# Projecting the first two gathered blocks ahead of the next sums, with products of constants on TensorE before the first rows

### What does this kernel compute?

```python
seq = (x @ W_seq).reshape(N, H, DH)                    # N=2048, H=16, DH=32
score1 = jnp.einsum('nhd,d->hn', seq, a1)
score2 = jnp.einsum('nhd,d->hn', seq, a2)
scores = leaky_relu(score1[:, :, None] + score2[:, None, :], negative_slope=0.2)
scores = scores + (1.0 - adj)[None, :, :] * -65500.0   # adj: some 5 entries a row
attn = softmax(scores, axis=-1)
hidden = jnp.einsum('hij,jhd->ihd', attn, seq).reshape(N, D_IN)
x = layernorm(x + elu(hidden @ W_out + b_out))
```

### What was edited?

Two constants are added. With AT_ONCE = 2, blocks 0 and 1 are turned and projected right after their own sums, ahead of the sums of the next block; `turn_hidden(2)` stays ahead of the sums of block 4, and `project(2)` ahead of those of block 5. In VectorE's queue `finish(0)` and `finish(1)` move ahead of the wait for the next block's gathered rows; in ScalarE's queue bias and copy of blocks 0 and 1 move ahead of the next block's exponentials. The two products that open banks 6 and 7 move from block 1 to block 0. With IDLE = 22, TensorE runs 22 products of constants into bank 0, which are overwritten, at the end of the stage before.

```diff
+    AT_ONCE = 2
+    IDLE = 22
...
+            def keep_busy(k, n):
+
+                for _ in range(n):
+                    t.matmul(bank(k), identh[:], iota[:, 0:512], start=True, stop=True)
...
                 for k in (2, 3):
                     open_bank(k)
+                keep_busy(0, IDLE)
...
                     for b in range(NB):
-                        if b == 1:
-                            open_bank(6)
-                            open_bank(7)
-                        if b >= 2:
+                        if 1 <= b <= AT_ONCE:
+                            pe.wait_ge(e_hid, b)
+                            turn_hidden(b - 1)
+                            project(b - 1)
+                        if b >= AT_ONCE + 2:
                             pe.wait_ge(e_hid, b - 1)
                             turn_hidden(b - 2)
-                        if b >= 3:
+                        if b >= AT_ONCE + 3:
                             project(b - 3)
                         pe.wait_ge(e_own, b + 1)
                         pe.wait_ge(hot_made, b + 1)
+                        if b == 0:
+                            open_bank(6)
+                            open_bank(7)
...
                     for b in range(NB):
+                        if 1 <= b <= AT_ONCE:
+                            lay_bias(b - 1)
+                            copy_turned(b - 1)
...
-                        if b >= 2:
+                        if b >= AT_ONCE + 2:
                             copy_turned(b - 2)
...
-                        if b >= 2:
+                        if b >= AT_ONCE + 2:
                             lay_bias(b - 2)
...
                         one_hots(1)
+                    if b <= AT_ONCE:
+                        finish(b - 1)
                     dve.wait_ge(e_gather[b % GR], 16 * KE * (b // GR + (b % GR > 0)))
                     arguments(b, 0, KE)
...
                     weigh(b, 0, KE)
-                    finish(b - 1)
+                    if b > AT_ONCE:
+                        finish(b - 1)
```

### What did one profiled run look like?

How to read it: one execution, slowest core, us unless ns; L and a number is a source line. 1 busy time by engine, 2 the same in 40 slices (tenths; PEclk the granted TensorE clock), 3 DMA queues, 4 the chain that set the end, 5 groups by cost and what they waited for, 6 DMA issues and landing times.

```text
span 505.0 us, 5236 instructions
## 1 busy us (share of the span) xinstructions
PE 377.3 (75%) x1646; PEld 199.7 (40%) x1646; DVE 334.2 (66%) x879; ACT 193.1 (38%) x414; POOL 185.3 (37%) x208
## 2 busy tenths in 40 slices
PE   1761021216999999699799988937899999999961
PEld 1320000003545544345378866812444444444430
DVE  2983000004398756489677778576899999999683
ACT  4830000005646472132245543421124646465732
POOL 7777777720000001000000000047887778784000
PEclk9995555557999999899999999967899999999986
DMA  7994000002243459732191111146666565553062
GB/s 279 380 324 151 0 0 0 0 0 83 81 136 119 167 132 254 137 64 84 45 351 45 66 43 66 63 117 186 172 180 182 155 168 161 163 156 107 0 251 89
DMA packets 37062, 65.11 MB, mean 129 GB/s; under 512 B 17952, under 2 KB 19104, under 8 KB 34976
## 3 DMA queue, kind: packets, MB, share of 16 engines
q1 hardware_dynamic: 27936, 42.46, 25.8%
q0 software_dynamic: 9088, 22.20, 16.3%
HBM read 53.50 MB, written 8.52 MB: 123 GB/s over the span
## 4 chain that ended last, share of the span: by engine, by line
PE 38%; issue 26%; POOL 22%; DVE 8%; DMA 2%; ACT 2%; POOLq 0%; SPq 0%; DVEq 0%; ACTq 0%
POOL avals L492 15%; PE ps L890 11%; PE ps L817 11%; PE ps L784 10%; POOL adjT L576 5%; DMA arenaA<-in_x_dram,curi 2%; PE ps L647 1%; PE ps L773 1%; PE ps L609 1%; PE ps L808 1%; POOL stage L564 1%; PE ps L764 1%; DVE arenaC L1644 1%; DVE stats L1650 1%; DVE arenaA L1215 1%
## 5 line engine op out<-in xcount | busy, mean ns | idle before, releaser
L609 PE MATMUL ps<-arenaB,adjT 128*128 128x512 f16 x512 | 126.4, 401 | 49.6 <-issue 35.1
L576 POOL DMA_INDIRECT adjT<-seqtab,eidx x80 | 82.5, 1032 | 153.9 <-DMA seqtab<-scores 132.0
L609 PEld LDWEIGHTS ps<-arenaB,adjT 128*128 128x128 f16 x512 | 51.1, 102 | 118.8 <-issue 50.0
L890 PE MATMUL ps<-adjT,stage 128*128 128x512 f32 x160 | 80.1, 642 | 11.9 <-DVE adjT L1823 11.9
L492 POOL DMA_INDIRECT avals<-in_adj_dram,aidx x79 | 76.5, 968 | 23.9 <-issue 23.9
L1211 DVE TENSOR_TENSOR arenaA<-iota,halves 128x2048 f16<-128x2048 f16 x15 | 18.3, 1223 | 80.7 <-ACT halves L938 71.2
L947 ACT COPY adjT<-ps 128x1024 f16<-128x1024 f16 x22 | 21.3, 1014 | 110.2 <-remote 83.9
L784 PE MATMUL ps<-stage 128*128 128x272 f32 x256 | 61.5, 394 | 1.5 <-ACT stage L1033 1.5
L817 PE MATMUL ps<-adjT 128*128 128x512 f32 x128 | 59.5, 609 | 4.0 <-ACT adjT L1054 4.0
L1823 DVE TENSOR_TENSOR adjT<-adjT 128x512 f32<-128x512 f32 x80 | 53.8, 734 | 1.8 <-ACT adjT L1132 1.2
L784 PEld LDWEIGHTS ps<-stage 128*128 128x128 f32 x256 | 47.4, 190 | 10.8 <-ACT stage L1033 2.0
(11 more groups left out here) (256 smaller groups left out, 491.2 us busy)
## 6 DMA issues: line engine op xcount, KB each, us to landing
stage<-in_adj_dram SPq DMA_DIRECT2D x16, 1024.0 KB
arenaA<-in_x_dram SPq DMA_DIRECT2D x4, 1024.0 KB
seqtab<-arenaA SPq DMA_DIRECT2D x16, 256.0 KB, 2.0
out_dram<-arenaC SPq DMA_DIRECT2D x16, 256.0 KB, 2.6
arenaB<-in_x_dram SPq DMA_DIRECT2D x1, 1536.0 KB, 10.8
adjT<-seqtab,eidx POOLq DMA_INDIRECT x80, 3.8
avals<-in_adj_dram,aidx POOLq DMA_INDIRECT x79
arenaC<-in_L_gnn_Wq_dram SPq DMA_DIRECT2D x1, 1024.0 KB
```

The costliest lines, as they stand in the source:

```text
L576: g.indirect_dma_start(out=G[:, b % GR, k, :], out_offset=None, in_=seqtab, in_offset=bass.IndirectOffsetOnAxis(ap=eidx[:, b * KE + k:b * ...
L609: ins = t.matmul(bank(4 + b % 2), adjT[:, b, j, :], xsplit[:, w, j, :], start=(j == 0 and w == 0), stop=(j == NB - 1 and w == 1))
L890: t.matmul(bank(2 + b % 2), ehot[:, b % 2, k, :], G[:, b % GR, k, 0:D], start=False, stop=(k == KE - 1), skip_group_check=True)
```

### What were the times without the change?

| | |
|---|---|
| median of 3 runs | 505.12 us (503.98 to 505.14) |
| the profiled execution's own time, and its span | 506.74 us, 505.0 us |
| TensorE (PE) busy | 377.3 us (75%) |
| VectorE (DVE) busy | 334.2 us (66%) |
| ScalarE (ACT) busy | 193.1 us (38%) |
| GpSimd (POOL) busy | 185.3 us (37%) |

### Did it help?

Slower: a run takes 0.71% more time than it did.

Over 14 runs of each, the changed kernel takes 507.62 us (505.18 to 508.96) and the kernel before 503.32 us (500.51 to 505.40). The ratio is 1.0071, with a 95% interval of 1.0047 to 1.0096: slower by some 3.6 us (0.0071 x 503.32); the medians differ by 4.3 us. The 14 times of the changed kernel lie in two groups, six from 505.18 to 506.21 us and eight from 507.53 to 508.96 us; the profiled execution, 506.21 us with a span of 504.5 us, is of the first. Single spans hide the change, as the stages ahead of the second layer vary by more than it: in the profiled execution of before the layer's first gather starts at 333.09 us, in that of after at 328.46 us.

What follows compares the result with a forecast made beforehand. TensorE was taken as the later limit at 8.59 us a block; its 3.44 us lead shrinks to 0.3 us, and VectorE's 1 us delay makes that a loss of about 0.7 us: 505.7 us, range 503.4 to 507.9.

Steps and rivals of the forecast that it cites:

- The way to the other side: Second layer: VectorE not late, bias earlier than read, whole projection saved, 505.1 - 3.4 = 501.7 us; chance of faster 0.17.
- The constants fit into the gap, and block 0 is summed faster, but finish(0) hardly ends before 349.3 us: Second layer's start: 22 products fit TensorE's 334.0 to 341.6 us wait; finish(0) needs GpSimd's split weights, done at 347.6 us.
- finish(1), ahead of block 2, makes VectorE start block 2 near 360 instead of 357.35 us: VectorE before block 2: projection 0 until about 354 us, block 1's sums 4.5 us more, then finish(1) of 1.3 us.
- projection 0: 3.44 us in the sum: TensorE ahead of block 1's sums: turn, copy and projection 0 from 349.3 to about 354 us, the projection taking 3.44 us.
- a clock drop as a possible 1 us: TensorE in the new gaps: a clock drop there could add 1 us to the forecast time.
- VectorE makes most of it up before block 4's rows land at 372.2 us, and owes 1 us: VectorE, blocks 2 to 4: formerly idle only 0.50 us before block 4; moving a finish forward leaves some 1 us owed.
- The step that failed beside it: Block 4's gathered rows: taken to land at 372.2 us, the time by which VectorE has to make up its delay.
- TensorE cannot use its lead of one projection, as the next ones wait for a bias that follows VectorE's ELU step: Projection 4: needs ScalarE's bias after VectorE's ELU step at 398.32 us, so the 3.44 us lead shrinks to 0.3 us.
- a lead of 0.3 us: TensorE at projection 4: what remains of its 3.44 us lead, about 399.7 us against 400.00 us before.
- Its sum of 398.32, 0.71 and 0.59 us: Projection 4: VectorE's ELU step at 398.32 us, 0.71 us to its sum, 0.59 us of copy, giving about 399.7 us.
- After that TensorE is the limit at 8.59 us a block in both: Behind projection 4: TensorE limits the kernels before and after alike, at 8.59 us a block.

### Why the prediction missed the size of the loss

The forecast was 505.7 us, some 0.6 us above the 505.12 us of the three runs known then, most likely within 0.3%, in a range of 503.4 to 507.9 us. Measured were 507.62 us against 503.32 us. The median lies in the range, but the ratio of 1.0071 means a loss of about 3.6 us where 0.7 us was forecast. That the median lies in the range is luck: the kernel before measured 1.8 us less over 14 runs than over those three, and 505.12 x 1.0071 would have been 508.7 us. The way to the other side that the prediction named, that VectorE is not late and a whole projection of 3.4 us is saved, needed a VectorE on time, and it was late.

**Main cause.** The change puts VectorE's work on block 2 behind the division of block 1 (finish(1)), and so behind sums that stand behind projection 0. With block 0 alone projected ahead, and the division of block 1 in its old place, the kernel took 504.09 us (ratio 1.0008, interval 0.9988 to 1.0029); with blocks 0 and 1, 507.62 us (1.0071). The step from one block to two makes VectorE wait 6.09 us for the sums of block 1 before it starts block 2. Block 2's arguments are made 28.7 us after the layer's first gather instead of 24.3 us, block 4's rows are taken up at 42.8 us instead of 39.1 us, and that lateness is kept up to projection 13 (147.3 against 143.6 us). The projections are not needed for a loss of this size: with the divisions of blocks 0 and 1 moved forward and no projection moved, the kernel took 505.84 us (1.0066), though there the time is lost on another path, told below.

**The constants fit into the gap, and block 0 is summed faster, but finish(0) hardly ends before 349.3 us: right on the gap and on finish(0), and the faster sum did not come reliably.** The forecast end of finish(0) is 16.2 us after the first gather; it was 16.1 us in the changed kernel. In four of the six kernels with constants the sums of block 0 ended 14.6 to 14.9 us after the first gather, in the other two at 16.2 and 16.3 us, against 15.5 us before and 16.0 us with the new order and no constants. With the constants alone the kernel took 502.94 us, ratio 0.9991. With the change but without constants it took 505.52 us (1.0049), so most of the loss is there without them; up to 1.1 us of the 3.6 us may be theirs, but the two intervals overlap.

**finish(1), ahead of block 2, makes VectorE start block 2 near 360 instead of 357.35 us: right in kind, too small, and the larger part of the miss.** That was a delay of 2.65 us; it was 4.4 us (28.7 - 24.3). The term that was mis-sized is projection 0: 3.44 us in the sum, 5.32 us in the trace, as it began at full clock and ran at half clock for a while (the granted clock is 0.99 in the 4 us before 346 us and 0.58 in the 4 us behind). The prediction had a clock drop as a possible 1 us, outside the likeliest sum. Without the constants, projection 0 took 3.67 us, but the sum of block 0 took 7.41 us instead of 4.82 us, and block 2 started at 28.4 us all the same. Only with more constants in the gaps was projection 0 at 3.67 us and the sum of block 0 at 6.15 us, below 7.41 us; block 2 then started at 27.3 us, 3.0 us late, and the kernel took 505.33 us (1.0037). What decides which of these products ran at half clock is not shown.

**VectorE makes most of it up before block 4's rows land at 372.2 us, and owes 1 us: wrong, as it owed 3.7 us.** Between block 2's arguments and the wait for block 4's rows VectorE has no idle time in either kernel, so it can gain only the 1.3 us of the finish that was moved forward and the old wait of 0.50 us. With 4.4 us of delay it is ready for block 4 at 41.8 us after the first gather (371.27 - 1.02 - 328.46) instead of 38.6 us (372.23 - 0.50 - 333.09), 3.1 us late, and would owe 2.6 us even had the rows landed as before. That is 1.8 us more than the forecast's 2.65 - 1.3 - 0.5, and comes from the wait above.

**The step that failed beside it took the landing of block 4's rows as fixed; that is worth the other 1.0 us.** GpSimd gathers them behind its split of block 2's weights, which are exponentials of VectorE's arguments. Before, those weights were ready at 358.91 us and used at 361.56 us, a slack of 2.65 us. In the changed kernel they are ready 4.9 us later: 4.4 us are VectorE's, and 0.5 us are ScalarE's, as the change also puts its copy of block 1 ahead of the exponentials of block 2 (VectorE's arguments are done at 357.93 us, the exponentials start at 358.46 us). GpSimd, which had no gap before, stands 2.88 us for them, the gather starts 2.5 us later, and gather and landing take 1.2 us longer, for which no run shows the reason. So the rows land too late even for a late VectorE: it still waits 1.02 us. The slack stood in the trace of before, and the forecast delay of 2.65 us would just have used it up; missing was to push the late block 2 through ScalarE's and GpSimd's queues. With more constants in the gaps, block 2 was 3.0 us late, near the forecast, and block 4 was 3.0 us late too, since VectorE waited 1.61 us for its rows.

**TensorE cannot use its lead of one projection, as the next ones wait for a bias that follows VectorE's ELU step: right, though most of the lead was gone before.** The late rows used it up already: the sums of block 4 start 45.7 us after the first gather (374.15 - 328.46), against 44.4 us before (377.51 - 333.09), where projection 1 still stood in front of them, and projection 2 is 2.3 us late (380.38 - 328.46 against 382.67 - 333.09). Then TensorE stands 0.80 us ahead of projection 3 until the bias is laid at 389.88 us, and so VectorE's lateness becomes TensorE's. By the prediction's own form, 3.7 us owed less a lead of 0.3 us is a loss of 3.4 us. (Its sum of 398.32, 0.71 and 0.59 us is 399.6 and not 399.7 us; nothing hangs on that.)

**After that TensorE is the limit at 8.59 us a block in both: right.** From projection 4 to projection 13 it is 76.92 us after and 76.82 us before, about 8.54 us a block, and TensorE is busy for all of the 75 us from 400 us on in the kernel before and from 399 us on in the kernel after.

**The two halves of the move are not to be added.** VectorE's early division alone, with the old order on TensorE, took 505.84 us (1.0066): it delays the weighting of block 2, whose sums start 29.2 us after the first gather instead of 26.7 us with the constants alone, and TensorE has no gaps from those sums on. TensorE's order alone, with the division of block 1 put back, took 508.17 us (1.0107), as projection 1 then holds up the sums of block 2, which end 42.2 us after the first gather. Together they cost 1.0071, about as much as the first alone, and in the traces less than the second (147.3 against 148.9 us at projection 13; the intervals overlap): the early division lets projection 1 start 30.3 us after the first gather (358.71 - 328.46) instead of 32.6 us (361.31 - 328.72).

The Trainium skill says in "PSUM — Partial Sum Buffer", section "Engine vs sequencer instructions", that the queues of ScalarE, VectorE and GpSimd are strictly first in, first out, and that TensorE's products start in program order. The traces agree as far as they go: where nothing holds VectorE, block 2 starts 23.8 us after the first gather, so its rows had very likely landed by then in the changed kernel too, and it still started at 28.7 us, behind finish(1).

### What carries over to other kernels?

Work put ahead of a sum in one engine's queue delays everyone who waits for that sum: follow the late result through every engine's queue, the gathering one included, until it comes back, and take no landing time as fixed when its gather stands behind work that depends on what you delay. An engine without gaps makes up only what was taken out of its queue and what it used to stand idle (here 1.3 and 0.50 us at VectorE). Measure the slack of each such queue in the old trace (here 2.65 us at GpSimd) against the whole delay (here 4.9 us), and price products at half clock where TensorE has just had gaps. An engine's lead is worth nothing while its next item waits for a bias or a buffer that a saturated engine hands back.

### What did the runs show of the hardware that was not expected?

- Constant products did not hold TensorE's clock up. In five of the six profiled kernels that ran them, the 22 products took 4.91 us (0.22 us each), all at full clock, and after gaps of 0.65 us and about 2.1 us (with two more products between) the ten row products of block 0 took 6.15 to 7.62 us; they are 4.5 us at full clock, and were 6.90 us before and 7.41 us with the new order and no constants. In the sixth, the changed kernel, the constants took 6.60 us, at half clock in part, and the sum of block 0 took 4.82 us.
- The same idle times ahead of a projection did not give the same clock. Behind 1.52 us ahead of the turn and 0.77 us behind it, projection 0 took 3.67 us in two kernels and 5.32 and 5.37 us in two others.
- Of the same kind: the Trainium skill says in "TensorE: Matmul & The Clock Gate", section "What's actually happening", that the number of slow products at a start differs from run to run of one kernel. One trace of each kernel can neither confirm nor refute that; across kernels with the same constants it did differ.
- The last two projections, each behind the same idle time of 2.00 us, took 3.67 us or 5.37 us each. From projection 13 to the end the eight traces show 27.0 to 30.0 us. That is nearly the size of the whole effect, so traces were compared at projection 13, and ends by many runs.
